# Dense bf16 products that nobody reads, put into TensorE's order of work at 26 places

**Profiler page.** How to read it: one execution, slowest core, us unless ns; L and a number is a source line. 1 busy time by engine, 2 the same in 40 slices (tenths; PEclk the granted TensorE clock), 3 DMA queues, 4 the chain that set the end, 5 groups by cost and what they waited for, 6 DMA issues and landing times.

```text
span 960.6 us, 20309 instructions
## 1 busy us (share of the span) xinstructions
PE 839.0 (87%) x7912; PEld 572.4 (60%) x7912; DVE 615.7 (64%) x2022; ACT 527.6 (55%) x942; POOL 219.0 (23%) x305
## 2 busy tenths in 40 slices
PE   4879879898998999898998898988898889976896
PEld 2337647676654566665765567655765576733565
DVE  5865586664868754677857677486785647644334
ACT  4543634556575498766484554846364447633542
POOL 2433243113122003321133104320052141100000
PEclk9989999999999799999999899999998799955799
DMA  9200122032032001032003300040203020220000
GB/s 320 79 1 12 34 61 51 4 89 67 25 82 73 2 1 36 1 77 67 3 2 97 79 1 3 2 111 18 61 3 78 1 57 13 68 67 13 1 1 23
DMA packets 23275, 42.85 MB, mean 45 GB/s; under 512 B 2814, under 2 KB 16652, under 8 KB 21388
## 3 DMA queue, kind: packets, MB, share of 16 engines
q1 hardware_dynamic: 23180, 41.55, 15.7%
HBM read 26.60 MB, written 14.68 MB: 43 GB/s over the span
## 4 chain that ended last, share of the span: by engine, by line
PE 59%; DVE 16%; ACT 11%; issue 10%; POOL 3%; SPq 1%; DMA 0%; POOLq 0%; DVEq 0%; ACTq 0%
PE bank L856 9%; PE bank L869 8%; PE bank L649 6%; PE bank L668 5%; PE bank L457 3%; PE bank_heads L802 3%; PE bank L452 3%; PE bank L592 3%; PE bank L788 3%; PE bank L637 2%; DVE sm L903 2%; DVE st L910 2%; PE bank L680 2%; PE bank L524 1%; POOL sm L1578 1%
## 5 line engine op out<-in xcount | busy, mean ns | idle before, releaser
L1578 POOL TENSOR_TENSOR sm<-sm,neg_half 128x4 f32<-128x4 f32 x56 | 60.4, 1078 | 558.0 <-DVE sm L924 539.7
L856 PE MATMUL bank<-T,w_we 128*128 128x512 f32 x192 | 106.0, 640 | 8.3 <-ACT HF L1536 8.1
L1536 ACT ACTIVATE HF<-bank,w_columns 128x512 f32<-128x512 f32 x96 | 65.6, 686 | 82.1 <-PE bank L856 81.6
L869 PEld LDWEIGHTS bank<-w_we,HF 128*128 128x128 f32 x768 | 94.0, 196 | 16.7 <-issue 15.9
L869 PE MATMUL bank<-w_we,HF 128*128 128x128 f32 x768 | 96.1, 280 | 0.2 <-DVE R L1347 0.2
L1515 ACT ACTIVATE PT<-bank 128x512 f32<-128x512 f32 x128 | 74.1, 596 | 33.7 <-PE bank L788 31.3
L903 DVE TENSOR_REDUCE sm<-bank 128x4 f32<-128x512 f32 (+1 forms) x104 | 65.1, 644 | 42.5 <-PE bank_heads L763 19.6
L1347 DVE SCALAR_TENSOR_TENSOR R<-bank,sm,R 128x128 f32<-128x128 f32 x192 | 53.9, 343 | 42.7 <-PE bank L869 42.7
L649 PE MATMUL bank<-A,w_w 128*128 128x128 f32 x512 | 72.3, 284 | 7.6 <-ACT HT L1471 3.9
L1597 POOL TENSOR_SCALAR PT<-w_shapes,sm 128x128 f32<-128x128 f32 x128 | 53.0, 433 | 99.5 <-DVE sm L1042 73.0
L649 PEld LDWEIGHTS bank<-A,w_w 128*128 128x128 f32 x512 | 62.4, 191 | 20.2 <-ACT HT L1471 9.6
(11 more groups left out here) (220 smaller groups left out, 1765.8 us busy)
## 6 DMA issues: line engine op xcount, KB each, us to landing
KS<-k_parts SPq DMA_DIRECT2D x16, 384.0 KB, 6.0
QS<-q_parts SPq DMA_DIRECT2D x16, 384.0 KB, 5.6
w_w<-in_w_w SPq DMA_DIRECT2D x2, 2048.0 KB, 13.0
k_parts<-PT SPq DMA_DIRECT2D x16, 256.0 KB, 3.0
q_parts<-HT SPq DMA_DIRECT2D x8, 384.0 KB, 2.6
A<-in_x SPq DMA_DIRECT2D x8, 256.0 KB, 3.0
CT<-in_ctxT SPq DMA_DIRECT2D x8, 256.0 KB
A<-in_ctx SPq DMA_DIRECT2D x8, 256.0 KB, 3.1
```

What stands on the lines that cost most here:

```text
L856: mm(bank[g][0][:], wt["we1"][:, e, f * P:(f + 1) * P], flat(T[g]), start=True, stop=True).then_inc(counted["e_up"][g], 1)
L869: last = mm(bank[g][1][:, b * P:(b + 1) * P], HF[e % 2][g][:, f, b * P:(b + 1) * P], wt["we2"][:, e, f, :], start=(f == 0), stop=(f == FT1 ...
L1536: act.activation(HFW[g][:, 2 * (e % 2) + f, :], bank[g][0][:], ACT.Gelu, bias=col["b1"][:, n:n + 1]).then_inc(counted["e_act"][g], 1)
L1578: pool.tensor_tensor(sm[6][g][:, first:first + GB], sm[7][g][:, 0:GB], neg_half[:], ALU.pow)\
```

**Old kernel.**

| | before |
|---|---|
| median of three runs | 959.75 us |
| the profiled execution | 962.4 us, span 960.6 us |
| mean granted TensorE clock | 0.932 of full speed |
| TensorE (PE) busy | 839.0 us (87%), 7912 products |
| VectorE (DVE) busy | 615.7 us (64%) |
| ScalarE (ACT) busy | 527.6 us (55%) |
| GpSimd (POOL) busy | 219.0 us (23%) |
| chain that ended last, by engine | PE 59%, DVE 16%, ACT 11%, issue 10%, POOL 3% |

**Computes.**

```python
x = LN(x + mamba(x))                # in_proj, conv of 4 taps, silu, scan of 4 heads, gate, out_proj
x = LN(x + cross_attention(x, ctx)) # 1 head, masked keys, softmax
x = LN(x + choice(x))               # 8 experts take 32 tokens of each sequence: w2 @ gelu(w1 @ x)
x = LN(x + linear_attention(x))     # 16 heads of 8, elu + 1
x = LN(x + heads(x, ctx))           # softmax(q k / sqrt(8)) v, 16 heads of 8
x = LN(x + mixture(x))              # 6 experts, top 2: w2 @ gelu(w1 @ x + b1)
```

**Change tried.** Two new letters may stand in TensorE's string. `m` is one product of a 128 x 128 and a 128 x 512 bf16 operand, both read from the constant tile `shapes`, into `bank_mamba`; `h` is the same into `bank_heads`. Nothing reads the results. A letter first waits until the tile that last took that bank has been read (`m_skip11`, `x_sum3`), if any took it. 103 letters stand at 26 places, in runs of one to eight; the order of the digits is as before. Of the 103, 38 (`h`) stand among the first 107 digits, 27 at six places in the middle, and 38 (`m`) at twelve places among the last 110 digits, where only tiles 6 and 7 are left.

```diff
--- before.py
+++ after.py
@@ -116,16 +116,17 @@
 
 TURNS = {
     "pe": (
-        "00000000011000000000201121000011001011001001111100100110102012000102100220010022110201210220012022100022"
-        "00112112121201020110120201001210112200100001200000000201000100000000100002100001212201212021220120102202"
-        "22002021010020121011002210100120002002112011111111221111231111331111313111331111111133121333333321331113"
-        "31231232112322131231311221322322323222112222132222311133123221312222232222334222444342234443432332433424"
-        "44224434344223324243434323243424323242442242222432432434243434343434354554533453335553443345435333333333"
-        "45433333333453333443334355543355453534533545455533533335354534354343333335435355435545455456565665644665"
-        "44445665444546644444444566444454444666446446444464456566546546446565444465644465445644444464644566456566"
-        "56665765776767577756657667775577775555775676755775767675675555555675576767555555555556755577765776757775"
-        "77575577677655557676565567765567575576575557667556676656666666666666666666666666667767777777667777777777"
-        "677776777766777777777777777776676666767767667767766777677766777677767767"
+        "0000000001hhh100000000020112100hhh0hhh01100101hhhhhhhh10hh010hhhhhhhh01111100100110102012000102100220010"
+        "0221102012102200120221000220hh0hhhhh1hhhh121121212010201101202010012101122001000012000000002010001000000"
+        "00100002100001212201212021220120102202220020210100201210110022101001200020021120111111112211112311113311"
+        "113131113311111111331213333333213311133123123211232mmm21312313112213223223232221122221322223111331232213"
+        "12222232222334222444342234443432hhhhhh332433424442244343442233242434343232434243232424422422224324324342"
+        "434343434343545545334533355534433454353333333334543333333345333344333435554335545hhhhhhhh353453354545553"
+        "35333353545343543433333354353554355454554565656656446654444566544454664444444456644445444466644644644446"
+        "4456566546546446565444465644465445644444464644566456566566657657767675777566576677755777755557756767557m"
+        "m757676756755555556mmmmmmm755767m67555555555556755577765776757775775755776776555576765655677655675755765"
+        "7555766755667665666666666666mmm66666666mmm66666667mmm767mmm7mmm7mmm7mmm7mmm7mmmmm76mm677mm777777mmmmm776"
+        "77776777766777777777777777776676666767767667767766777677766777677767767"
     ),
     "dve": (
         "00110000000000100020020000102101011100100101101000100001100111112112221221200002112102200101220220010111"
@@ -155,10 +156,14 @@
 }
 
 
-def turns(engine, steps):
+def turns(engine, steps, fillers):
 
     done = {}
-    for tile in map(int, TURNS[engine]):
+    for turn in TURNS[engine]:
+        if turn in fillers:
+            yield fillers[turn], None, None
+            continue
+        tile = int(turn)
         n = done.get(tile, 0)
         done[tile] = n + 1
         yield steps[n], tile // LANES, tile % LANES
@@ -194,10 +199,10 @@
             taken[q, g] += 1
             return sequence[q][g]
 
-        def run(eng, engine, steps):
-
-            assert tiles * len(steps) == len(TURNS[engine])
-            for step, i, g in turns(engine, steps):
+        def run(eng, engine, steps, fillers={}):
+
+            assert tiles * len(steps) == sum(turn not in fillers for turn in TURNS[engine])
+            for step, i, g in turns(engine, steps, fillers):
                 step(i, g)
 
         def number(i, g):
@@ -443,6 +448,15 @@
             pe.wait_ge(*loaded("shapes"))
             pe.wait_ge(constants, N_CONSTANTS)
             mm, tr = pe.matmul, pe.transpose
+            dense = wt["shapes"][:, 0:W // 2].bitcast(BF16)
+            shared = {}
+
+            def filler(k, last_read):
+                def step(i, g):
+                    if k in shared:
+                        pe.wait_ge(*at(*shared[k], last_read))
+                    mm(bank[0][k][:], dense[:, 0:P], dense, start=True, stop=True)
+                return step
 
             def to_c(g, k, src, step, ready=(None,) * GB):
 
@@ -476,6 +490,7 @@
             def m_xs1(i, g):
                 if ahead(i, g):
                     pe.wait_ge(*at(*ahead(i, g), "m_skip11"))
+                shared[3] = i, g
                 wide(g, 3, wt["inT"][:, 384:512], flat(T[g]), "m_xs1")
 
             def m_c(i, g):
@@ -754,6 +769,7 @@
                         pe.wait_ge(*at(i, g, "x_q_sb"))
                         if ahead(i, g):
                             pe.wait_ge(*at(*ahead(i, g), "x_sum3"))
+                        shared[2] = i, g
                     if n >= 1:
                         pe.wait_ge(counted["x_amax"][g], nth(i, g, "x_amax", 2 * n - 2))
                     q_set, k_set = stacks(i, g)
@@ -885,7 +901,7 @@
                 x_values(15), x_rows(0), x_rows(1), x_at, x_out, e_xt, e_gt, e_gate_rows, e_up(0), e_up(1), e_ct,
                 e_b2, e_up(2), e_up(3), e_down(0), e_up(4), e_up(5), e_down(1), e_up(6), e_up(7), e_down(2), e_up(8),
                 e_up(9), e_down(3), e_up(10), e_up(11), e_down(4), e_down(5),
-            ])
+            ], {"m": filler(3, "m_skip11"), "h": filler(2, "x_sum3")})
 
 
         @block.vector
```

**Forecast.** TensorE was taken to set the pace (87% busy, 59% of the chain of waits). Gains of 11 us in the last stretch and 7 us elsewhere, less 4 us for overruns, made net 14 us: 946 us, range 936 to 958.

**Effect.** Run time went down by 0.84%.

The changed kernel took 955.21 us (median of 18 runs, 950.39 to 962.57), the kernel before 965.32 us beside it (18 runs, 957.44 to 974.17). The ratio is 0.9916, 95% interval 0.9889 to 0.9944: 8.1 us less, between 5.4 and 10.7. The forecast was 946 us from 959.75 us, 14 us less. The three runs that it started from lie at the lower end of the 18.

The account below looks back on a forecast made before the run.

Parts of the forecast that it names:

- the fillers would hold the upper one: All 103 fillers: they keep TensorE's clock up; the opposite case, clock not held, was put at about 975 us.
- the last stretch: Where two tiles are left: weights and values steps perhaps 6 us, transposes and output products 5 more, 11 us gained.
- fillers that overrun their gap: Fillers longer than their gap, above all before the clock has risen: a cost of about 4 us.
- The loop of maxima: Three fillers, about 0.75 us, fit the 0.79 us gap that VectorE ends before each step, so the loop gains nothing.
- The start and the middle: Clock falls there hold about 30 us of lost work; fillers reach some, other waits absorb part: 7 us gained.

**Why the prediction had the direction and the cause right and the size wrong.**

The main cause of the measured outcome is TensorE's clock: 103 dense products that nobody reads keep it at the upper level for more of the time, and the kernel gets 8.1 us faster (ratio 0.9916, 0.9889 to 0.9944). That it is the clock and not the waits or the places is shown by the run in which each filler had 8 columns instead of 512, with the same waits at the same places: ratio 0.9993 (0.9966 to 1.0020), with a mean clock over the timed runs of 0.934, beside 0.932 for the kernel before and 0.960 for the changed one.

**The clock has two levels, and dense bf16 products lift it.** The two levels stood in rows of before, and the forecast assumed that the fillers would hold the upper one. Both held: in every trace the granted clock is 1.00 or 0.50, and the time at 0.50 fell from 130 us to 65 us. The Trainium skill says of the levels in "TensorE: Matmul & The Clock Gate", Part 1, that in the traces which it measured the gate passes 4 or 8 of every 8 clock pulses and nothing between. The eleven traces here agree.

**The step that failed: the last stretch was put at 11 us of the 14.** The forecast added 11 us for the last stretch, where two tiles are left, and 7 us for the rest, and took off 4 us for fillers that overrun their gap. The 38 fillers of the last stretch, alone in the string, made the kernel 1.7 us faster (ratio 0.9982, 0.9953 to 1.0011), and the kernel with the other 65 took 0.9888 of the time before, no more than the one with all 103. In the traces the stretch gave more, 4.6 us in the changed kernel and 3.7 us by the average below. (Lead means here by how much earlier the same product starts than in the kernel before.) All of these are far from 11.

Behind 785 us (time of the kernel before) the time at the lower clock fell from 58 to 27 us. TensorE was busy for 41.6 us of the first and 23.7 us of the second; in the rest of the time it waited. As half of its busy time at the lower clock is work lost, the loss fell by about 9 us, from 21 to 12. Of these 9 us the trace shows 4.6 as time won. Rows show where more than half of the difference went, in the first and third of these points; for about 2 us no row was found.

- Nine fillers cost more than they filled. At the lower clock three take 1.46 us, and the gap that they stand in is 0.96 us at two of the three places (the wait for ScalarE's sum) and 0.79 us at the third. The kernel's lead shrank by 1.6 us over the three places, some 0.3 us of it because the clock fell a little earlier; with the nine taken out it shrank by 0.2 us. The forecast had taken off 4 us for such overruns, all stretches together, and had compared three fillers with a gap at the upper clock alone (0.75 us into 0.79). TensorE's timeline of the kernel before, at the second place:

```profile
852.39 0.66 PE L802 MATMUL bank_heads<-PT,A 128*32 128x128 f32 x8 [0.96 <-ACT A L1521]
```

- The clock did not rise before the last of the nine. It stayed at the lower level through three groups of three in 14 us and rose at 852.8 us, 0.4 us behind the third; in the kernel before, without fillers, it stayed there for 48 us (844.2 to 892.0). With the nine taken out it rose 3.4 us later in that kernel's own time, as the second of the groups that stand in every step of the maxima ended. In the trace with the 38 alone it had stayed low just as long as without the nine, 20.4 us. So it is not shown what the nine brought, if anything.
- The chain of the norm did not get shorter. The changed kernel gains 2.4 us on the kernel before from 864 to 870 us, and then its next values wait for 1.64 us, since ScalarE must first take rows of the norm behind VectorE and GpSimd. 1.25 us of the lead went there. The wait in the changed kernel, from TensorE's timeline:

```profile
869.74 1.25 PE L458 MATMUL bank_mamba<-w_shapes 128*128 128x512 bf16 x5
872.64 0.43 PE L818 MATMUL bank_heads<-PT,A 128*32 128x128 f32 x8 [1.64 <-ACT PT L1531]
```

- A fall that the kernel before does not have at that place, 23 us behind the last filler, gave 1.7 us back; it is counted in the 27 us. The same sixteen products of the mixture, in the kernel before and in the changed one:

```profile
908.33 1.95 PE L869 MATMUL bank<-w_we,HF 128*128 128x128 f32 x16
```

```profile
894.99 3.00 PE L885 MATMUL bank<-w_we,HF 128*128 128x128 f32 x16
```

**The loop of maxima "gains nothing".** This was wrong too, in the other direction. In this loop TensorE makes scores, VectorE takes their maxima, and TensorE waits for it. The forecast took the 0.79 us of waiting before a step for VectorE's own time. A step came every 1.40 us before and every 1.19 us after, and the products of a step took 0.61 us before and 0.40 us after; each side waits for the other. VectorE's timeline of before and of after (start, duration, idle before):

```profile
864.87 0.69 DVE L903 TENSOR_REDUCE sm<-bank_heads 128x4 f32<-128x512 f32 x1
865.47 1.48 DVE L903 TENSOR_REDUCE sm<-bank 128x4 f32<-128x512 f32 x2
866.87 0.68 DVE L903 TENSOR_REDUCE sm<-bank_heads 128x4 f32<-128x512 f32 x1
```

```profile
854.20 0.68 DVE L919 TENSOR_REDUCE sm<-bank_heads 128x4 f32<-128x512 f32 x1
854.79 1.28 DVE L919 TENSOR_REDUCE sm<-bank 128x4 f32<-128x512 f32 x2
855.99 0.68 DVE L919 TENSOR_REDUCE sm<-bank_heads 128x4 f32<-128x512 f32 x1
856.59 1.28 DVE L919 TENSOR_REDUCE sm<-bank 128x4 f32<-128x512 f32 x2
```

Two reductions in a row took 1.48 us before, a gap of 0.2 us between them counted in, and 1.28 us after, with no gap. Over six steps that is 1.2 us.

**The start and the middle were put at 7 us, less a part of the 4 us for overruns.** There are eleven traces: before, after, eight with some of the fillers, and the one with all 103 at 8 columns, which counts as without. For each stretch the change of the lead was averaged over the traces that have the wide fillers of that stretch and over those that don't; the difference is an estimate of what they bring there (us, minus is earlier).

| stretch of the kernel before | fillers | with | without | difference, with its standard error |
|---|---|---|---|---|
| to 122 us | 27 | +2.2 | +1.4 | +0.8 (1.0) |
| 122 to 215 | 11 | -1.0 | +0.1 | -1.1 (0.6) |
| 215 to 342 | 3 | -2.3 | -1.2 | -1.1 (0.8) |
| 342 to 727 | 14 | +1.4 | +1.9 | -0.5 (1.4) |
| 727 to 785 | 10 | -5.3 | -2.8 | -2.5 (1.3) |
| 785 to the end | 38 or 29 | -2.5 | +1.2 | -3.7 (1.2) |

The sum is -8.2 us, beside 8.1 us in the timed runs; the sum has a standard error of 2.7 us, so that so close an agreement is in part chance. By this estimate about half was made ahead of the last stretch, above all by ten fillers between 727 and 785 us, where the clock was at the lower level for 24 of the 58 us before. There the traces without these fillers gained 2.8 us as well, because the one trace of the kernel before spends longer at the lower clock there than any other does (24 us, the others 0 to 17). For all of this the forecast had 3 to 7 us, by how much of its 4 us is counted here, and that was close to the 4.4 us of the table. Its 11 us for the last stretch was three times the 3.7 us of the table; had all of the 4 us been counted there, 7 us would still be twice as much.

**What stays open.** Timed alone, the parts don't add up: 38 fillers 0.9982, 13 fillers 0.9985, 52 fillers 1.0011, together 0.9978 by multiplication, while 103 gave 0.9916, 94 gave 0.9903 and the 65 (13 and 52) gave 0.9888, the last from six runs. Either parts help each other, since a product that comes earlier or later meets another fall, or the 65 were lucky. By the table they would bring 4.4 us and not the 10.8 measured. No run separates these two.

**The time before.** The forecast started from 959.75 us, the median of three runs within 0.2% of each other. Over 18 runs the same kernel had a median of 965.32 us and spread over 16.7 us. 946 us was 14 us below the low start; the measured 955.21 us is 4.5 us below it and 10.1 us below the median of the 18.

**What to carry to other kernels.**

Filling TensorE's idle time with dense products does keep its clock up, but time at the lower clock that is won back is worth only the part in which TensorE itself sets the pace: here 65 us less of it in the traces gave 12 us. Size a filler against its gap at the lower clock, since that is where it first runs: nine fillers that were too long for their gaps cost more than 1 us, and without them the kernel was as fast (ratio 0.9903 beside 0.9916). Where the clock falls differs from run to run, so a place where one trace shows a fall is not yet a place worth a filler, and one pair of traces says little about a gain below 1%.

**What the runs showed of the hardware that was not expected.**

- The same program took from 957.44 to 974.17 us in 18 runs. In three later series, each on one chip, it took 958.5 to 976.56 us (29 runs), 956.04 to 969.08 us (23) and 957.3 to 973.35 us (29). The runs move with the mean granted clock: in the first of these series, without its longest run, the clock was between 0.925 and 0.940, and the time fell by about 0.6 us for each 0.001 of it; in the other two it fell by 0.8 and 0.6 us. The Trainium skill says in "TensorE: Matmul & The Clock Gate", Part 1, that how long the first products of a kernel run at the lower clock depends on the phase in which it happens to start, and so differs between runs. Here the clock falls at other times from run to run in the middle of the kernel as well, which may have the same cause; no run here controlled the phase.
- A higher mean clock is not always a shorter time. With the last 38 fillers alone the mean clock over the timed runs was 0.944 and the ratio 0.9982; with the other 65 alone it was 0.953 and 0.9888; with all 103 it was 0.960 and 0.9916.
- TensorE can be busy for most of a stretch at the lower clock and stay there. In the kernel before, the clock was at the lower level from 844.2 to 892.0 us; from 845 to 855 us TensorE was busy for 8.1 of 10 us, with steps of weights and values every 1.12 us and two waits of 0.96 us between them. No run was made to find out why.
